# The norms ahead of a scan: statistics of x three batches ahead, and VectorE's batch in one piece

### Which function is being tuned?

```python
mod = (_silu(c) @ wmod).reshape(8, 6, 1, 128)
sa, ca, ga, sb, cb, gb = (mod[:, i] for i in range(6))
ga = (2 * (ga >= 0) - 1) * jnp.maximum(jnp.abs(ga), 0.25)      # and gb alike
h = _layernorm(x) * (1 + ca) + sa                              # x: 8 x 512 x 128
# attn: 
xn = _layernorm(h) * ln_gamma + ln_beta
delta = sigmoid(xn @ w_delta + b_delta)                        # 16 states
B_t = xn @ w_in + b_in
gate = sigmoid(xn @ w_gate + b_gate)
h_t = tanh(h_prev * delta_t @ A + B_t)                         # scan over 512 steps
x = x + ga * (hs @ C * gate + h)
# ffn: 40 experts, the best 6 of each token, on _layernorm(x) * (1 + cb) + sb
x = x + gb * ffn(...)
```

### What was edited?

Each batch of x has a semaphore of its own. VectorE takes the statistics of x of batches 0, 1 and 2 first (`look_ahead`), and then each batch in one piece: scale, shift, statistics and moments, and behind it the look-ahead of the batch three further on. The modulation columns and `ga_rep` are made behind the step of batch 4, the parts of the gate bias behind the step of batch 5. On TensorE `make_ga` stands behind the projection of batch 3 (in the place of nine matmuls on zeros), and the rest of the set-up products (`make_small`) behind that of batch 4.

```diff
@@ -207,7 +207,7 @@
         in_cond = sem("in_cond")
         in_wmod = sem("in_wmod")
         in_small = sem("in_small")
-        in_x = [sem(f"in_x{k}") for k in range(B // 2)]
+        in_x = [sem(f"in_x{b}") for b in range(B)]
         in_affine = sem("in_affine")
         in_w = sem("in_w")
         in_late = sem("in_late")
@@ -313,7 +313,8 @@
         gu_view = gate_up[0:E_R].rearrange("(pair e2) (gu i) h -> e2 gu i pair h", e2=2, gu=2)
         kept_w = nc.dram_tensor("kept_w", [2, E_R + 1, 512], F32, kind="Internal").ap()
         N_SETUP_CONST = 11
-        N_X = 4
+        N_X = 2
+        AHEAD = 3
         LOW, GONE = -3.0e38, 3.0e38
 
         def wait(eng, s, value):
@@ -369,7 +370,7 @@
             sp.dma_start(wmod_sb[:, :], wmod).then_inc(in_wmod, 16)
             sp.dma_start(bg3[:, :], b_gate.unsqueeze(0).broadcast_to([3, P])).then_inc(in_bg, 16)
             for b in range(B):
-                sp.dma_start(x_all[0:HALF, b, :, :], x_halves[b, 0]).then_inc(in_x[b // 2], 16)
+                sp.dma_start(x_all[0:HALF, b, :, :], x_halves[b, 0]).then_inc(in_x[b], 16)
             sp.dma_start(gb_col[:, 0:1], ln_gamma.unsqueeze(1)).then_inc(in_affine, 16)
             sp.dma_start(gb_col[:, 1:2], ln_beta.unsqueeze(1)).then_inc(in_affine, 16)
             sp.wait_ge(w_pad_done, 1)
@@ -603,14 +604,14 @@
             a = nc.scalar
             act.dma_start(c_row[:, :], cond).then_inc(in_cond, 16)
             for b in range(2):
-                act.dma_start(x_all[HALF:P, b, :, :], x_halves[b, 1]).then_inc(in_x[0], 16)
+                act.dma_start(x_all[HALF:P, b, :, :], x_halves[b, 1]).then_inc(in_x[b], 16)
             act.wait_ge(pool_const, 1)
             a.activation(warm[:, 0:1], minus_half[:, 0:1], ACT.Silu)
             act.wait_ge(in_cond, 16)
             a.activation(c_silu[:, :], c_row[:, :], ACT.Silu).then_inc(c_silu_done, 1)
             a.activation(warm[:, 1:2], minus_half[:, 0:1], ACT.Sigmoid)
             for b in range(2, B):
-                act.dma_start(x_all[HALF:P, b, :, :], x_halves[b, 1]).then_inc(in_x[b // 2], 16)
+                act.dma_start(x_all[HALF:P, b, :, :], x_halves[b, 1]).then_inc(in_x[b], 16)
 
             def take_rows(k):
 
@@ -831,83 +832,61 @@
             chain(v.tensor_copy(bg_part[:, 0, :], bg3[:, :]))
             dve.wait_ge(ct_mm, 1)
             v.tensor_copy(c_silu_t[:, :], bank[:, SETUP_B, 0:B]).then_inc(ct_done, 1)
-            dve.wait_ge(pool_const, N_SETUP_CONST)
-            chain(v.tensor_tensor(bg_rest[:, 0, :], bg3[:, :], bg_part[:, 0, :], ALU.subtract))
-            chain(v.tensor_copy(bg_part[:, 1, :], bg_rest[:, 0, :]))
-            chain(v.tensor_tensor(bg_rest[:, 1, :], bg_rest[:, 0, :], bg_part[:, 1, :], ALU.subtract))
-            v.tensor_copy(bg_part[:, 2, :], bg_rest[:, 1, :])
-            chain(v.tensor_scalar_mul(bg_mix[:, :], bg_part[:, 0, :], ident[0:3, 0:1]))
-            chain(v.scalar_tensor_tensor(out=bg_mix[:, :], in0=bg_part[:, 1, :], scalar=ident[0:3, 1:2], in1=bg_mix[:, :],
-                                         op0=ALU.mult, op1=ALU.add))
-            v.scalar_tensor_tensor(out=bg_rows[:, :], in0=bg_part[:, 2, :], scalar=ident[0:3, 2:3], in1=bg_mix[:, :],
-                                   op0=ALU.mult, op1=ALU.add).then_inc(bg_done, 1)
-            dve.wait_ge(in_x[0], 16 * N_X)
-            spread(lambda j: x_all[:, 0, j, :], stats1[:, 0], spread1)
-            dve.wait_ge(spread1, 1)
-            moments(0, 0, stats1, moments1)
-            spread(lambda j: x_all[:, 1, j, :], stats1[:, 1], spread1)
-            dve.wait_ge(spread1, 2)
-            moments(0, 1, stats1, moments1)
-
-            dve.wait_ge(mod_mm, 1)
-            raw = bank[:, SETUP_B, GA * B:NMOD * B].rearrange("p (m b) -> p m b", b=B)
-            chain(v.tensor_copy(modt[:, GA:NMOD, :], raw))
-            chain(v.tensor_scalar_add(modt[:, CB1, :], modt[:, CB1, :], 1.0))
-
-            both = modt[:, GA:GB + 1:GB - GA, :]
-            chain(v.tensor_scalar(mod_tmp[:, 0, :, :], both, 0.0, 2.0, ALU.is_ge, ALU.mult))
-            chain(v.tensor_scalar_add(mod_tmp[:, 0, :, :], mod_tmp[:, 0, :, :], -1.0))
-            chain(v.tensor_tensor(mod_tmp[:, 1, :, :], both, mod_tmp[:, 0, :, :], ALU.mult))
-            chain(v.scalar_tensor_tensor(out=both, in0=mod_tmp[:, 1, :, :], scalar=MOD_FLOOR,
-                                         in1=mod_tmp[:, 0, :, :], op0=ALU.max, op1=ALU.mult))
-            v.tensor_copy(ga_rep[:, :, :, :], modt[:, GA, :].rearrange("p (b4 g) -> p g b4", g=GROUPS).unsqueeze(3)
-                          .broadcast_to([P, GROUPS, BG, 2 * S])).then_inc(ga_done, 1)
-
-
-            def scale(b, par, has_last):
-
-                if has_last:
-                    dve.wait_ge(spread2, b)
+            def step(b, par):
+
                 dve.wait_ge(z1_done, b + 1)
                 v.scalar_tensor_tensor(out=h_all[:, b, :, :], in0=row(R_CA1, b), scalar=1.0, in1=h_all[:, b, :, :],
                                        op0=ALU.add, op1=ALU.mult).then_inc(h_chain, 1)
-                if has_last:
-                    moments(1, 1 - par, stats2, moments2)
-
-            def shift(b, par, has_ahead):
-
-                if has_ahead:
-                    dve.wait_ge(spread1, b + 3)
                 dve.wait_ge(h_chain, b + 1)
                 v.tensor_tensor(h_all[:, b, :, :], h_all[:, b, :, :], row(R_SA, b), ALU.add).then_inc(h_done, 1)
-                if has_ahead:
-                    moments(0, par, stats1, moments1)
-
-            def spread_h(b, par):
                 dve.wait_ge(h_done, b + 1)
                 spread(lambda j: h_all[:, b, j, :], stats2[:, par], spread2)
-
-            def step(b, par, has_last, has_ahead):
-                scale(b, par, has_last)
-                if has_ahead:
-                    dve.wait_ge(in_x[(b + 2) // 2], 16 * N_X)
-                    spread(lambda j: x_all[:, b + 2, j, :], stats1[:, par], spread1)
-                shift(b, par, has_ahead)
-                spread_h(b, par)
-
+                dve.wait_ge(spread2, b + 1)
+                wait(dve, shape2, b - 1)
+                moments(1, par, stats2, moments2)
+
+            def look_ahead(b, par):
+
+                dve.wait_ge(in_x[b], 16 * N_X)
+                spread(lambda j: x_all[:, b, j, :], stats1[:, par], spread1)
+                dve.wait_ge(spread1, b + 1)
+                wait(dve, shape1, b - 1)
+                moments(0, par, stats1, moments1)
+
+            for b in range(AHEAD):
+                look_ahead(b, b % 2)
             dve.wait_ge(rows_act, 2)
-            step(0, 0, False, True)
-            step(1, 1, True, True)
-            dve.wait_ge(rows_act, 4)
-            for i in range(0, (B - 4) // 2):
-                step(i * 2 + 2, 0, True, True)
-                step(i * 2 + 3, 1, True, True)
-            step(B - 2, 0, True, False)
-            step(B - 1, 1, True, False)
-            dve.wait_ge(spread2, B)
-            dve.wait_ge(rstd2_done, B - 2)
-            moments(1, 1, stats2, moments2)
-
+            for b in range(B):
+                if b == 2:
+                    dve.wait_ge(rows_act, 4)
+                step(b, b % 2)
+                if b + AHEAD < B:
+                    look_ahead(b + AHEAD, (b + AHEAD) % 2)
+                if b == B - 1 - AHEAD:
+                    dve.wait_ge(mod_mm, 1)
+                    raw = bank[:, SETUP_B, GA * B:NMOD * B].rearrange("p (m b) -> p m b", b=B)
+                    chain(v.tensor_copy(modt[:, GA:NMOD, :], raw))
+                    chain(v.tensor_scalar_add(modt[:, CB1, :], modt[:, CB1, :], 1.0))
+
+                    both = modt[:, GA:GB + 1:GB - GA, :]
+                    chain(v.tensor_scalar(mod_tmp[:, 0, :, :], both, 0.0, 2.0, ALU.is_ge, ALU.mult))
+                    chain(v.tensor_scalar_add(mod_tmp[:, 0, :, :], mod_tmp[:, 0, :, :], -1.0))
+                    chain(v.tensor_tensor(mod_tmp[:, 1, :, :], both, mod_tmp[:, 0, :, :], ALU.mult))
+                    chain(v.scalar_tensor_tensor(out=both, in0=mod_tmp[:, 1, :, :], scalar=MOD_FLOOR,
+                                                 in1=mod_tmp[:, 0, :, :], op0=ALU.max, op1=ALU.mult))
+                    v.tensor_copy(ga_rep[:, :, :, :], modt[:, GA, :].rearrange("p (b4 g) -> p g b4", g=GROUPS).unsqueeze(3)
+                                  .broadcast_to([P, GROUPS, BG, 2 * S])).then_inc(ga_done, 1)
+                if b == B - AHEAD:
+                    dve.wait_ge(pool_const, N_SETUP_CONST)
+                    chain(v.tensor_tensor(bg_rest[:, 0, :], bg3[:, :], bg_part[:, 0, :], ALU.subtract))
+                    chain(v.tensor_copy(bg_part[:, 1, :], bg_rest[:, 0, :]))
+                    chain(v.tensor_tensor(bg_rest[:, 1, :], bg_rest[:, 0, :], bg_part[:, 1, :], ALU.subtract))
+                    v.tensor_copy(bg_part[:, 2, :], bg_rest[:, 1, :])
+                    chain(v.tensor_scalar_mul(bg_mix[:, :], bg_part[:, 0, :], ident[0:3, 0:1]))
```

(42 more changed lines are left out.)

### What did one profiled run look like?

How to read it: one execution, slowest core, us unless ns; L and a number is a source line. 1 busy time by engine, 2 the same in 40 slices (tenths; PEclk the granted TensorE clock), 3 DMA queues, 4 the chain that set the end, 5 groups by cost and what they waited for, 6 DMA issues and landing times.

```text
span 386.0 us, 6185 instructions
## 1 busy us (share of the span) xinstructions
PE 367.1 (95%) x1768; PEld 285.8 (74%) x1768; DVE 282.6 (73%) x766; ACT 247.5 (64%) x469; POOL 250.6 (65%) x287
## 2 busy tenths in 40 slices
PE   8378899999999999999999999999999999999995
PEld 5343387887768878878887888888878887888883
DVE  5898567266799769776967795698669866967663
ACT  4799665457847675757585577648675757555551
POOL 4687866526968656855776586568656856666562
PEclk9959999999999999999999999999999999999998
DMA  7891000000595961893199149914971695189401
GB/s 213 162 191 37 1 0 2 2 2 9 170 205 123 222 134 33 185 213 68 37 221 210 34 94 222 183 28 102 220 150 29 147 214 111 34 192 212 87 3 28
DMA packets 27627, 43.70 MB, mean 113 GB/s; under 512 B 2813, under 2 KB 8128, under 8 KB 27592
## 3 DMA queue, kind: packets, MB, share of 16 engines
q1 hardware_dynamic: 26856, 42.10, 52.4%
q10 hardware_dynamic: 736, 1.18, 1.0%
HBM read 40.64 MB, written 2.64 MB: 112 GB/s over the span
## 4 chain that ended last, share of the span: by engine, by line
PE 83%; ACT 5%; DVE 3%; issue 1%; POOL 1%; POOLq 0%; DVEq 0%; ACTq 0%
PE bank L1420 23%; PE bank L1422 22%; PE bank L1421 22%; PE bank L1336 2%; ACT xn_all L639 2%; PE bank L1355 2%; PE bank L1310 2%; PE bank L1404 2%; ACT h_all L631 2%; PE bank L1330 1%; PE bank L1315 1%; PE bank L1396 1%; PE bank L1416 1%; PE bank L1290 1%; PE bank L1440 1%
## 5 line engine op out<-in xcount | busy, mean ns | idle before, releaser
L568 POOL TENSOR_TENSOR act_lo<-gu_raw,act_hi 128x512 fp32r<-128x512 f32 x127 | 164.9, 1304 | 89.4 <-ACT act_hi L741 82.1
L1103 DVE TENSOR_TENSOR bank<-gu_raw,bank 128x512 f32<-128x512 f32 x125 | 86.3, 691 | 62.1 <-ACT gu_raw L748 35.2
L741 ACT ACTIVATE act_hi<-gu_raw 128x512 fp32r<-128x512 f32 x128 | 80.4, 628 | 53.6 <-DVE gu_raw L1124 43.6
L748 ACT ACTIVATE gu_raw<-bank 128x512 f32<-128x512 f32 x128 | 75.3, 589 | 46.7 <-PE bank L1422 46.4
L1420 PE MATMUL bank<-h_hi,w_hi 128*128 128x512 f32 x254 | 103.5, 408 | 0.7 <-DVE gu_raw L1124 0.6
L1422 PE MATMUL bank<-h_hi,w_lo 128*128 128x512 f32 x254 | 100.6, 396 | 0.0
L1421 PE MATMUL bank<-h_lo,w_hi 128*128 128x512 f32 x254 | 100.5, 396 | 0.0
L1420 PEld LDWEIGHTS bank<-h_hi,w_hi 128*128 128x128 f32 x254 | 47.8, 188 | 13.2 <-DVE gu_raw L1124 1.6
L1422 PEld LDWEIGHTS bank<-h_hi,w_lo 128*128 128x128 f32 x254 | 47.8, 188 | 11.4
L1421 PEld LDWEIGHTS bank<-h_lo,w_hi 128*128 128x128 f32 x254 | 47.8, 188 | 9.8
L1420 PE MATMUL bank<-act_hi,w_hi 128*128 128x512 f32 x128 | 51.1, 399 | 0.1
(11 more groups left out here) (184 smaller groups left out, 510.1 us busy)
## 6 DMA issues: line engine op xcount, KB each, us to landing
scan_in<-kept_w SPq DMA_DIRECT2D x16, 512.0 KB, 13.3
route_own<-kept_w SPq DMA_DIRECT2D x16, 512.0 KB, 13.7
x_all<-kept_w SPq DMA_DIRECT2D x14, 512.0 KB, 6.0
rows_room<-kept_w SPq DMA_DIRECT2D x14, 512.0 KB, 9.8
gu_raw<-_L_ffn_gate_up_proj_dram SPq DMA_DIRECT2D x4, 512.0 KB, 9.7
rows_room<-kept_w SPq DMA_DIRECT2D x8, 256.0 KB, 7.1
out_dram<-dn_raw SPq DMA_DIRECT2D x15, 128.0 KB, 2.3
x_all<-in_L_attn_x_dram ACTq DMA_DIRECT2D x8, 128.0 KB, 5.3
```

Source lines behind the costliest of these rows:

```text
L568: g.tensor_tensor(act_lo[:, p % 4, :], act4[:, p % 4, :], act_hi[:, p % 4, :].bitcast(F32), ALU.subtract).then_inc(lo_done, 1)
L741: a.activation(act_hi[:, slot, :], act4[:, slot, :], ACT.Identity).then_inc(hi_done, 1)
L748: a.activation(silu_g[:, q % 3, :], bank[:, GATE_B[p % 2], :], ACT.Silu).then_inc(silu_done, 1)
L1103: v.tensor_tensor(bank[:, UP_B[p % 4], :], silu_g[:, q % 3, :], bank[:, UP_B[p % 4], :], ALU.mult).then_inc(gated_done, 1)
```

### How long did it take before?

| | before |
|---|---|
| time, median of 3 runs | 386.68 us (386.43 to 387.66) |
| time of the profiled execution | 387.78 us |
| span of the profile | 386.0 us |
| PE / DVE / ACT / POOL busy | 95% / 73% / 64% / 65% |
| mean granted TensorE clock | 0.984 |
| the first three of the 40 slices, TensorE's clock in tenths | 9, 9, 5 |

### What happened to the run time?

Run time went up by 0.61%.

The changed kernel takes 389.56 us (median of 5 runs, 389.21 to 389.76) against 386.68 us before (5 runs, 386.43 to 387.66): a ratio of 1.0061, 95% interval 1.0045 to 1.0078. It is slower. The two medians alone would give 1.0074, because the runs of before fall into two groups about 1.1 us apart and its median lies in the lower one.

A forecast was written before the change was run, and what follows sets the result against it. The last batch's statistics on VectorE end the norm stage: 10.55 + 8 x 2.61 + 5 x 1.19 + 1.95 + 1.57 = 40.9 us against 39.5. Of 1.4 us, 0.4 is absorbed; about 1.0 later gives 387.7 us, range 386.2 to 389.2.

The forecast's parts named there:

- the likelier one named: Whole kernel: slower, chance 0.46, against 0.43 for within 0.3% and 0.11 for faster.
- VectorE's own row of work: Norm stage on VectorE: its work added up without waits for ScalarE, last statistics at 40.9 us against 39.5.
- the first step's start: VectorE, start of norm stage: begins at about 10.55 us instead of 11.78, gaining at most ScalarE's 1.23 us wait.
- eight steps in one piece: VectorE, norm stage: 2.61 us for each batch, waits for its own results included, against about 2.41 interleaved.
- five look-aheads: VectorE, behind the first step: 1.19 us each, five instead of six.
- the two chains: VectorE, between steps of batches 4, 5 and 6: gate bias 1.95 us, modulation columns and GA rows 1.57, 3.5 together.
- The pause of 1.28 us before the last step: VectorE, end of norm stage: its 1.28 us wait for ScalarE vanishes but is more than filled.
- Of the 1.4 us I let the projection absorb 0.4: Norm stage to scan: 0.4 of 1.4 us lateness absorbed, an estimate; the projection also waited for batch 6; scan 1.0 later.
- the longer early rest: TensorE, early: its clock falling in this rest would cost more than forecast; no size or separate chance given.
- the step in one piece: VectorE, each batch: waiting for its own results makes 2.61 us, against about 2.41 interleaved.
- its way to the other side: Norm stage: batch 6's moments no longer held back, dependent waits free, late columns in gaps; scan 1.3 us sooner, 385.4 us.

### Why was the prediction partly right?

**The main cause.** Set-up work was taken out of time in which its engines had little else to do, at the start, and put at the end of the norm stage, where VectorE's and TensorE's work lies on the way to the scan's start. With everything else of the change kept, that move took the kernel from 0.9979 of the time before to 1.0061, 0.82% or about 3.2 us. Taken in this order, TensorE's new order alone cost about 1.8 us of it (0.9979 to 1.0026), and the two late chains on VectorE (the modulation columns with `ga_rep`, and the parts of the gate bias) about 1.4 us more (1.0026 to 1.0061). Put on the kernel before without the steps in one piece, the move cost 1.2%.

**Forecast: slower, 387.7 us; measured 389.56 us.** The direction was the likelier one named, by little, and the size was too small: 1.0 us forecast, 2.9 measured by the medians. The median lies above the range of 386.2 to 389.2; the ratio of all runs, 1.0061, would put the time at 389.0, just inside.

**Right: VectorE's own row of work.** The prediction added up the first step's start, eight steps in one piece, five look-aheads (the statistics of x of a later batch) and the two chains, and put the end of the last statistics at 40.9 us; it came at 41.44. The terms held: start 10.88 us for 10.55, a step 2.64 for 2.61, a look-ahead 1.17 for 1.19, the chains 1.94 and 1.48 for 1.95 and 1.57. The pause of 1.28 us before the last step vanished, as said, and was more than filled.

**The step that failed: "Of the 1.4 us I let the projection absorb 0.4".** The 1.4 us were the lateness of VectorE's last statistics, and the projection is TensorE's last product ahead of the scan. The prediction took the last batch's statistics for what ends the norm stage. In both profiles the chain of waits runs through the batch before it, batch 6: its moments came 1.15 us later and its root on GpSimd took 0.33 us longer, and nothing of these 1.48 us was absorbed. Then TensorE's part behind that batch's normalization grew by another 1.46 us, from 4.23 to 5.69. The sum had no term for it: I had priced VectorE's chains and left TensorE's half of the same move without a price.

In the changed kernel that term is the clock. TensorE's rest before batch 5 grew to 2.55 us, and its clock went from 2.4 to 1.2 GHz (granted 1.00, then 0.50 from 40 to 46 us). With matmuls on zeros put into TensorE's rests before batches 5 and 6 the clock stayed full, TensorE's part took 4.23 us again, and the second half of the scan's input was written from 47.41 instead of 48.70 us; the ratio went from 1.0061 to 1.0042, with intervals that overlap. The late chains are what made the rest long: with only these two put back at their old places it was 1.72 us and the clock stayed at 1.00.

The place of the small set-up products (`make_small`), behind the projection of batch 4, has a price of its own where VectorE is earlier. VectorE's copies wait for them, and the last batch's normalization stands behind the copies. With the two chains back at their old places VectorE waited 2.73 us for these products and the kernel took 388.04 us; moving only these products a batch sooner as well gave 386.31 us. In the changed kernel the same wait was 1.49 us, and it was not on the chain: the last batch's normalization ended at 45.08 us, before TensorE came to that batch at 45.61.

The Trainium skill's page "TensorE: Matmul & The Clock Gate", section "Loop structure matters more than you think", says that the loop nest decides whether TensorE stays at the full clock, and shows a long wait for a transfer ahead of every matmul as the case that loses it. The trace agrees in kind, though here it was a single wait, for ScalarE's result: a projection behind it took 1.92 us at the half clock, and 1.12 us with the rests filled. The prediction named the clock as a risk, but in another place, the longer early rest. The clock did fall there, with TensorE idle for 7.28 us before the first transposes, but those took 1.09 us before the change too.

**Wrong in sign: the step in one piece.** The prediction charged it 0.2 us a batch for waiting for its own results. The charge is real (3.81 us with look-ahead against 3.54), yet with that part alone the kernel took 386.26 us, 0.9979 of before. The earlier the batch's moments leave VectorE, the earlier GpSimd and ScalarE can follow: batch 6's moments ended at 36.33 us there, against 37.65 before, when they stood behind a product that waited for batch 7. The prediction gave this as its way to the other side, 385.4 us, and tied it to late chains that fit into gaps. The chains fit into no gap, and the part that was good for 0.2% was drowned by them.

**Shown and open.** That moving the set-up work costs the time, and that the small products cost 1.7 us with the chains early, is shown by runs. That half of the loss in the profile is lateness (1.15 us at batch 6's moments, 0.33 on GpSimd's root) and half TensorE's half clock is read from the two chains of waits and from the trace with the rests filled. How many of the 2.9 us the clock takes in the median stays open: the trace says 1.3 us at the scan's start, the ratios 0.2% with overlapping intervals. Open is also what the changed kernel takes with only the small products moved sooner.

### What carries over to other kernels?

Set-up work that sits in an engine's idle time at the start can be nearly free: here taking 3.4 us of it out of VectorE's start brought the first step forward by 0.90 us. Before moving it to "the end of the stage", ask which engine's row is full there and what stands behind it in program order. Price such a move on every engine that has a half of it, also for what waits on its results: here, with VectorE's chains at their early places, a few small products on TensorE, moved one batch sooner, were worth 1.7 us. And a change of three parts can hold one that helps: tried alone, the step in one piece was 0.2% faster.

### What did the runs show of the hardware?

Waiting for one's own result is not free on VectorE. Between the scale of a batch and the next independent instruction 0.61 us passed (11.78 to 12.39 before, for an instruction of 0.69 us), between the scale and the shift that waits for it 0.69 us (14.73 to 15.42 after, for one of 0.66 us). The Trainium skill's page "VectorE: DVE Perf Modes", section "The DRAIN you can't avoid", gives a measurement of eight copies that took the same time with a semaphore after each as with one after the last. For these other instructions the trace differs, by 0.08 us a wait, and the whole step with look-ahead takes 3.81 instead of 3.54 us.

GpSimd's small instructions that begin while VectorE works on two large tensors (the scale or the shift of a batch, 128x512) end just behind it. An addition or product of 128x4 elements that takes 0.20 us took 0.64 us then: in the timeline of GpSimd after, `nm` starts at 15.55 and ends at 16.19, just behind VectorE's shift of 15.42 to 16.13.

```profile
13.87 0.20 POOL L471 TENSOR_TENSOR nm<-mv,minus_one 128x4 f32<-128x4 f32 x1
...
15.55 0.64 POOL L471 TENSOR_TENSOR nm<-mv,minus_one 128x4 f32<-128x4 f32 x1
```

With the steps in one piece this meeting came at the same place in several batches (again at 19.36, 23.17 and 26.99 us, 0.64 us each time). On the chain of waits batch 6's root took 2.40 instead of 2.07 us: its power instruction, begun at 39.66 during VectorE's shift (39.40 to 40.11), took 1.33 us instead of 1.01. The Trainium skill's page "Advanced Engine Details and Errata", section "Mode Summary", says that VectorE's second SBUF port is shared with GpSimd, and that GpSimd's instructions and VectorE's two-port instructions (2p) block each other. The 0.64 us look like such a block, though no run here shows which port it was, or that the shift ran as a two-port instruction.
